# Third attention: the mask added to the maxima's scores by TensorE instead of VectorE

### What is the reference?

```python
q = jnp.einsum('bse,ehd->bhsd', query, Wq) + bq[:, None, :]      # 16 heads of 8
k = jnp.einsum('bte,ehd->bhtd', key, Wk) + bk[:, None, :]
v = jnp.einsum('bte,ehd->bhtd', value, Wv) + bv[:, None, :]
logits = jnp.einsum('bhsd,bhtd->bhst', q, k)
logits = jnp.where(mask[:, None, :, :], -1e8, logits)            # a mask for each query and key
score = jax.nn.softmax(logits, axis=-1)
attn = jnp.einsum('bhst,bhtd->bhsd', score, v) / jnp.sqrt(8.0)
out = jnp.einsum('bhsd,hdo->bso', attn, Wo) + bo
x = x + out                                                      # then a router and 8 experts
```

### What was edited?

For the third attention, TensorE writes the mask of the queries (`mask_qk`, times identity) into both banks of a max turn, and the scores are then accumulated on top of it. VectorE's two operations (add the mask from SBUF, maximum of the sum) become one reduce over the two banks, the form that the first attention has. The tile `junk`, a semaphore and one wait go away, and four warming matmuls ahead of turns 1 and 2 are taken out. `mask_qk` is still made by GpSimd, as before.

```diff
-        FILLS = {..., (1, 2): 2, (2, 1): 3, (2, 2): 4}
+        FILLS = {..., (1, 2): 2, (2, 1): 1, (2, 2): 2}
...
                 dve.wait_ge(a.max_ps, g * a.maxima + b + 1)
-                if a.mask == "full":
-                    for j in range(2):
-                        V.tensor_tensor_reduce(out=junk[:, at + j, :], in0=PS[:, at + j, :], in1=mask_qk[:], scale=1.0, scalar=LOWEST,
-                                               op0=ALU.add, op1=ALU.max,
-                                               accum_out=mst[:, g, b, ROW_MAX + HALF * j:ROW_MAX + HALF * j + 1]).then_inc(a.turn_done if j else a.max_cell, 1)
-                elif a.keys == BANK:
+                if a.keys == BANK:
                     V.tensor_reduce(mst[:, g, b, ROW_MAX:P:HALF], PS[:, at:at + 2, :], AX.X, ALU.max).then_inc(a.turn_done, 1)
...
             values(2, 3)
-            dve.wait_ge(mask1_ready, 2)
             operands_and_maxima(2)
...
+                if a.mask == "full":
+                    pe.wait_ge(mask1_ready, 1)
+                    for j in range(2):
+                        mm(PS[:, at + j, :], identb[:], mask_qk[:], start=True, stop=False, skip_group_check=True)
                 if b == 0:
                     operands_ready(i, g)
                 for c in range(a.per_bank):
...
                         last = mm(PS[:, at + j, c * a.keys:(c + 1) * a.keys], Qop[i][head_rows(j), pair, q * P:(q + 1) * P],
-                                  Kop[i][head_rows(j), pair, :], start=True, stop=True)
+                                  Kop[i][head_rows(j), pair, :], start=a.mask != "full", stop=True, skip_group_check=True)
```

More of the change, by code:

```diff
@@ L39 @@
 MASKED = -(2.0 ** 99)
-LOWEST = -3.0e38
 TWO_OF_MINUS_ONE = struct.unpack("f", struct.pack("I", 0xBF80BF80))[0]
@@ L95, in __init__ @@
         self.max_ps = s("max_ps")
-        self.max_cell = s("max_cell")
         self.row_ps = s("row_ps")
@@ L200, in build @@
         mask_kq_swapped = sb("mask_kq_swapped", [P, SK], BF16)
-        junk = sb("junk", [P, 4, BANK], BF16)
         mcol = sb("mcol", [P, PAIRS, 2])
@@ L364, in build @@
         TOKENS_EARLY = 2
-        FILLS = {(0, 0): 3, (0, 2): 3, (0, 5): 1, (0, 6): 1, (0, 9): 3, (0, 11): 1, (0, 15): 1, (1, 0): 2, (1, 2): 2, (2, 1): 3, (2, 2): 4}
+        FILLS = {(0, 0): 3, (0, 2): 3, (0, 5): 1, (0, 6): 1, (0, 9): 3, (0, 11): 1, (0, 15): 1, (1, 0): 2, (1, 2): 2, (2, 1): 1, (2, 2): 2}
         VALUE_BANK = (6, 6, 6, 3)
```

### Where does the old version spend its time?

How to read it: one execution, slowest core, us unless ns; L and a number is a source line. 1 busy time by engine, 2 the same in 40 slices (tenths; PEclk the granted TensorE clock), 3 DMA queues, 4 the chain that set the end, 5 groups by cost and what they waited for, 6 DMA issues and landing times.

```text
span 137.3 us, 3038 instructions; the slowest of 8 cores (136.5 to 137.3 us)
## 1 busy us (share of the span) xinstructions
PE 119.7 (87%) x1160; PEld 71.7 (52%) x1170; DVE 79.9 (58%) x220; ACT 76.1 (55%) x182; POOL 32.5 (24%) x70
## 2 busy tenths in 40 slices
PE   7898788879886969896778999996989999999993
PEld 2465332323323434553433999542336457999992
DVE  1406858899996225369544756436988133687400
ACT  4276389988888722467740660134366741599600
POOL 8879989930000002090001000200000001000000
PEclk9999999999999999999999988888888888888887
DMA  3779975000000000002599998000000000000000
GB/s 56 193 144 236 282 190 178 4 0 5 0 2 0 5 0 0 0 5 116 112 139 166 389 322 303 33 0 2 0 5 0 0 5 0 5 2 0 0 0 19
DMA packets 7486, 10.02 MB, mean 73 GB/s; under 512 B 680, under 2 KB 4784, under 8 KB 7472
## 3 DMA queue, kind: packets, MB, share of 16 engines
q1 hardware_dynamic: 7056, 9.44, 26.6%
q10 hardware_dynamic: 416, 0.39, 0.8%
HBM read 9.37 MB, written 0.46 MB: 72 GB/s over the span
## 4 chain that ended last, share of the span: by engine, by line
PE 62%; DVE 20%; ACT 9%; issue 4%; DMA 3%; DVEq 0%; ACTq 0%
PE PS L1005 10%; PE PS L1311 9%; DVE mst L779 8%; PE PS L1167 7%; PE PS L1333 7%; PE PS L1107 5%; PE PS L1142 5%; ACT prob L573 4%; DVE junk L775 4%; PE PS L1326 3%; DMA pack_fold<-in_fold 3%; DVE mst L781 3%; PE PS L1060 2%; PE PS L1180 2%; PE PS L1133 1%
## 5 line engine op out<-in xcount | busy, mean ns | idle before, releaser
L573 ACT ACTIVATE prob<-PS 128x512 f32<-128x512 f32 x56 | 30.6, 596 | 11.9 <-PE PS L1142 11.7
L1005 PE MATMUL PS<-warm 128*128 128x512 bf16 x90 | 26.8, 418 | 2.3 <-POOL warm L437 0.9
L419 POOL TENSOR_TENSOR rs<-mv,minus_half 128x1 f32<-128x1 f32 (+1 forms) x5 | 2.9, 581 | 76.3 <-DVE mv L701 76.3
L779 DVE TENSOR_REDUCE mst<-PS 128x2 bf16<-128x1024 f32 x16 | 19.1, 1228 | 3.1 <-PE PS L1107 3.0
L1005 PEld LDWEIGHTS PS<-warm 128*128 128x128 bf16 x100 | 10.0, 108 | 12.4 <-issue 5.2
L1167 PE MATMUL PS<-prob,Vop 128*9 128x128 f32 (+1 forms) x320 | 15.7, 329 | 0.3 <-ACT prob L573 0.3
L1107 PE MATMUL PS<-Kop,Qop 64*128 64x512 bf16 (+1 forms) x64 | 11.0, 367 | 3.4 <-DVE mst L781 1.0
L1142 PE MATMUL PS<-Qop,Kop 64*128 64x128 bf16 (+1 forms) x160 | 11.3, 246 | 2.7 <-ACT prob L573 2.0
L1311 PE MATMUL PS<-xT,w1s 128*128 128x128 f32 x80 | 12.1, 301 | 0.0
L615 ACT ACTIVATE hid<-PS,w1s 128x128 f32<-128x128 f32 x40 | 10.9, 360 | 1.5 <-PE PS L1311 1.4
L1311 PEld LDWEIGHTS PS<-xT,w1s 128*128 128x128 f32 x80 | 11.0, 214 | 0.1
(11 more groups left out here) (212 smaller groups left out, 177.3 us busy)
## 6 DMA issues: line engine op xcount, KB each, us to landing
w1s<-in_w SPq DMA_DIRECT2D x1, 2064.0 KB, 13.1
w2s<-in_w SPq DMA_DIRECT2D x1, 2048.0 KB, 19.3
w1s<-in_w SPq DMA_DIRECT2D x1, 1032.0 KB, 10.9
w2s<-in_w SPq DMA_DIRECT2D x1, 1024.0 KB, 14.8
Kop<-kept_k SPq DMA_DIRECT2D x12, 64.0 KB
pack_middle_rows<-in_middle_rows SPq DMA_DIRECT2D x1, 584.0 KB, 9.6
pack_middle<-in_middle SPq DMA_DIRECT2D x1, 448.0 KB, 7.8
kept_k<-kparts SPq DMA_DIRECT2D x1, 384.0 KB, 2.3
```

The source lines that it names most:

```text
L573: S.activation(prob[:, u % 2, (2 * k + s % 2) * BANK:(2 * k + s % 2 + 1) * BANK], PS[:, score_place(i, s), :], ACT.Exp, scale=a.exp_scale) ...
L779: V.tensor_reduce(mst[:, g, b, ROW_MAX:P:HALF], PS[:, at:at + 2, :], AX.X, ALU.max).then_inc(a.turn_done, 1)
L1005: mm(PS[:, bank, :], repeated(P), repeated(BANK), start=True, stop=True)
```

### How long did it take before?

| | before |
|---|---|
| time, median of 3 runs | 138.93 us (138.88 to 139.52) |
| profiled execution, its own time | 139.11 us |
| its span, slowest core (core 6) | 137.3 us |
| TensorE busy in the span | 119.7 us (87%) |
| VectorE busy | 79.9 us (58%) |
| ScalarE busy | 76.1 us (55%) |
| masked maxima (L775), 16 | 10.1 us busy, mean 686 ns |
| mean granted TensorE clock, core 6 | 0.921 |

### Did it help?

Run time went up by 3.0%.

| | before | after |
|---|---|---|
| time, median of 6 runs each | 138.99 us | 142.78 us |
| ratio, 95% interval | | 1.0295 (1.0263 to 1.0327) |
| span of the profiled slowest core | 137.3 us | 140.9 us |
| third attention, from the start of its query operand matmuls to the start of its output projection | 22.00 us | 25.77 us |

The changed kernel is about 3% slower. The ratio leaves out three of the six runs after, in which two or four cores were granted a clock of 0.987 or 1.00 and the others about 0.92; their times (142.39 to 142.72 us) are near those of the three that count (142.83 to 143.74 us).

A forecast was written before the change was run, and what follows sets the result against it. TensorE was taken as nearly full, VectorE's cheaper maximum helping only in the first part. Added masks of 3.2 us, less 1.0 and 0.4 absorbed, leave about 1.8 us more: 140.7 us, range 139.6 to 141.6.

The forecast's parts named there:

- Slower, because added matmuls cost more than the cheaper maximum saves: Third attention: TensorE's added matmuls outweigh VectorE's saving of 0.7 us over eight turns; about 1.8 us slower, chance 0.79.
- Turns 0 and 1 pay nothing: First two max turns of the third attention: masks stand in waits, in place of four warming matmuls, at no cost.
- Two masks cost 0.53 us a turn, 3.2 us in six turns: TensorE in turns 3, 4, 6, 7, 8 and 10: two added 512-column matmuls take 0.53 us a turn, 3.2 us together.
- Idle time, drains and VectorE's start take 1.0 us, waits for ScalarE 0.4: Third attention: TensorE's 0.48 us idle, drains and 0.2 us won at the start absorb about 1.0; ScalarE waits about 0.4.
- VectorE's saving counts only before the first row step, 0.2 us: VectorE's maxima: the reduce saves 0.09 us a turn, 0.7 over eight turns, but only 0.2 before the first row step.
- Nothing from the clock: All four profiled stretches of the third attention: granted clock is 0.81, so no time was taken from it.

### Why the direction was right and the size wrong

The third attention, from the start of its query operand matmuls to the start of its output projection, takes 3.77 us longer (22.00 and 25.77 us), and that is the whole loss. Its turns in which maxima are computed are numbered 0, 1, 3, 4, 6, 7, 8 and 10; each got a pair of mask matmuls. A row turn (2, 5, 9 and 11) is where TensorE transposes finished maxima. The main cause: the new pairs stand in TensorE's queue, and in the last six of these turns nothing waits long enough to hide them. There they made the queue 4.33 us longer, about 3.2 us for their columns and 1.15 for the change of the array's tile shape on the way in and out of each pair, and only 0.57 us of it was covered elsewhere. With masks by TensorE in all turns and VectorE's old operation kept, the kernel took 1.0211 times the time before (136.25 beside 133.48 us, at a granted clock of 1.00), no less than the whole change takes at that clock (136.11 beside 133.78, ratio 1.0139, 1.0066 to 1.0212). At the clock of 0.81, where the change was timed, the ratio is 1.0295, and 142.78 us stand where 140.7 with at most 141.6 was forecast.

1. *Slower, because added matmuls cost more than the cheaper maximum saves.* Right, as just said.

2. *Turns 0 and 1 pay nothing.* Right. With the masks moved to TensorE in these two turns alone the kernel took 133.37 us beside 133.48, ratio 0.9988 (0.9951 to 1.0026). They replace warming matmuls and waits.

3. *Two masks cost 0.53 us a turn, 3.2 us in six turns.* This is the first mis-sized term: it measured 4.33 us. The columns were right, but the 0.53 was taken from matmuls of one shape in a row. The masks have a tile of 128 rows and the scores around them one of 64. From the masks' start to that of the scores the traces show 0.63 us instead of 0.53, and 0.37 instead of 0.26 us ahead of the masks, so each change of shape costs about 0.10. The trace before had this already: 0.37 us from the scores of turn 4 at 97.89 to the masks of the next score step at 98.26, where a score step followed by the scores of a turn, of one shape, takes 0.26 (97.63 to 97.89). Counted by starts over the six turns: 6 x 0.63 = 3.78 us; 3 x 0.11 = 0.33 where the masks follow scores; 0.08, 0.04 and 0.10 where they follow the transposing matmuls of a row turn; sum 4.33 and not 3.2. The run that isolates it gave the masks the scores' tile shape and left their columns in time as they were: the stage fell from 23.15 to 21.99 us, 1.16 less, and the kernel from 136.11 to 135.12 us. With half of these columns the stage fell by another 1.09 us, so the columns are paid too. The Trainium skill, "TensorEngine Tiling (Array Packing)", Key Properties under Tiling Modes, says that changing the tiling mode, not just the tile, drains the engine. The trace agrees in so far as each such change costs about 0.10 us here.

4. *Idle time, drains and VectorE's start take 1.0 us, waits for ScalarE 0.4.* This is the second mis-sized term: 1.4 us were forecast and 0.57 came. Between the first row turn and turn 10, TensorE's waits, read from the gaps between starts, summed to 1.01 us before (0.29 for ScalarE, 0.39 and 0.33 for VectorE) and to 0.60 after, so 0.41 was taken up; the part ahead of the first row turn gave 0.16 (4.41 us before, 4.25 after). Two of the three waits closed, but the one ahead of the second row turn grew from 0.39 to 0.60. Before:

```profile
99.18 0.44 PE L1142 MATMUL PS<-Qop,Kop 64*128 64x128 bf16 x8
99.83 0.24 PE L1097 MATMUL PS<-identb,mst 64*128 64x64 bf16 x4 [0.21 <-DVE mst L775]
```

After:

```profile
99.91 0.44 PE L1137 MATMUL PS<-Qop,Kop 64*128 64x128 bf16 x8
100.77 0.24 PE L1088 MATMUL PS<-identb,mst 64*128 64x64 bf16 x4 [0.42 <-DVE mst L771]
```

The gaps of 0.65 and 0.86 us hold 0.26 of columns; the rest is the wait. The late masks made turn 4's maximum late, and TensorE then waited for it. The forecast had seen that the maxima of turns 3 and 6 would start 0.4 to 0.6 us later (they start 1.00 instead of 0.34 us after VectorE takes up the row turn's result), but not that TensorE would wait for such a maximum again. The balance leaves nothing that drains gave: 4.33 - 0.41 - 0.16 = 3.76 us, beside 3.77 us measured for the stage.

5. *VectorE's saving counts only before the first row step, 0.2 us.* Nearly right with the masks there, and wrong without them. With the masks on TensorE in both, the stage took 23.15 us with the new maximum and 23.52 with the old one, so 0.37 us is won, 0.29 of it ahead of the first row turn. Without any masks in the maxima the reduce wins more: the stage took 20.02 us against 20.50 with the old maxima in six of the eight turns, and the mean span of the cores at a clock of 1.00 fell from 131.06 to 130.47 us. VectorE did set the pace there, and the change moved that pace to TensorE. The time of the kernel itself did not resolve this gain (0.9999, 0.9957 to 1.0041).

6. *Nothing from the clock.* Right for the comparison as timed, 0.81 on both sides. In the same profiled execution of the changed kernel two cores were granted 1.00 in the stage and passed it in 23.15 us instead of 25.77.

At a clock of 1.00 the kernel before has no trace. From its spans its stage is estimated at 20.7 us, so the change costs about 2.4 us there: 1.16 for the shape (23.15 to 21.99), 1.09 and 0.88 for the two halves of the columns (to 20.90 and to 20.02), less about 0.7 for the cheaper maximum. What stays open: a complete mask in the scores' tile shape, for which no run gave a time; the two runs with masks in that shape left half of the mask out.

### What carries over to other kernels?

Cost an added matmul from the gaps between starts around the place where it will stand, with the tile shape of its neighbours: a pair that is 0.53 us among its like took 0.63 us plus up to 0.11 on entry here. The gap at a change of shape is not slack, and a wait for another engine is slack only if the late work doesn't feed that engine. Moving work between two engines that alternate costs nothing only in the turns where the receiver really waits; here those were two of eight.

### What was not expected of the hardware?

- The cost of changing the tile shape hardly depended on the clock: 0.63 - 0.53 = 0.10 us at 0.81 and, from 0.54 us against 0.43 and 0.32 against 0.23 us in the scores' shape, 0.11 and 0.09 us at 1.00.
- The granted clock differed between cores of one die in one execution of one program: spans of 140.0 and 140.3 us at 0.919 on cores 0 and 1, and 133.6 and 135.5 us at 0.987 and 1.000 on cores 2 and 3. On core 3 the third attention was the following, 2.6 us shorter than on core 7:

```profile
91.90:115.05 23.15, 21.08 (x301) 9.41 (x301) 13.50 (x24) 11.29 (x25) 0.00 (x0) 1.00 0.01 1
```

- Half-height matmuls on both halves of the rows ran side by side: two of 64 rows and 512 columns took 0.22 us from their start to the next group, and four took 0.43. A warming matmul of 128 rows and 512 columns took 0.23 us to the start of the masks behind it, at the same clock:

```profile
92.37 0.39 PE L996 MATMUL PS<-warm 128*128 128x512 bf16 x1
92.60 0.59 PE L1095 MATMUL PS<-mask_qk,identb 128*128 128x512 bf16 x2
```
